# One layer on 8 cores: scan steps of two groups, decay rows from one table, sums of squares as rows

## The chip, the cores and the metric

The kernel runs on the 8 cores of one Trainium2 chip. Each core takes one half (512 tokens) of one of four sequences. The cores do not exchange data: a core of a second half computes again, from the first half's tokens, the state that is carried over. The metric is the device time of the slowest core, in microseconds. The engines are TensorE (PE, with its weight loads PEld), VectorE (DVE), ScalarE (ACT), GpSimd (POOL) and SyncE (SP), which issues all transfers.

## The reference

The layer norm of x (4 x 1024 tokens, 256 wide) feeds a state-space block and a feed-forward block, both added to x. Cut to what matters:

```python
z, xBC, dt = split((xn @ W_in + b_in) * mup_vector)
x, B, C = split(silu(causal_conv4(xBC) + conv_b))   # 32 heads of 64; 8 groups of 32 states
dt = softplus(dt + dt_bias); a = exp(-dt * exp(A_log))
state[t] = a[t] * state[t-1] + dt[t] * x[t] B[t]    # per head
y = state . C + D_param * x
y = y * silu(z)
y = y * rsqrt(mean(y*y over the 256 of a group) + eps) * norm_w
attn = y @ W_out + b_out
probs = softmax(xn @ W_router.T); weights of the two largest of 8 experts
ffn = shared(xn) * sigmoid(xn @ W_sgate.T) + sum_e weight_e * expert_e(xn)
```

## The kernel before

**Stages.** The weights come in as f32 and are split into two f16 parts. The expert stage follows the hand-written list `MAIN`: it mixes the projection and convolution of the previous half and of the own half (20 blocks of 128 channels each) with 17 blocks (NF) of 128 hidden rows of the shared and routed experts. Then comes the scan: 4 chunks (q) of 128 tokens by 8 groups (g) of four heads, 32 steps s = 8q + g. Last comes the tail: gates z, the norm of each group, and the product with W_out.

**Expert block n** (`expert_block`): gate and up products (L570 to L572), then products (L724) that spread the routing weights over the hidden rows. `cmbb` holds the three bf16 parts of the 9 weights per token in 27 rows; a selection matrix picks the row of one part of 32 hidden rows. In a block whose four parts belong to several experts, a product for all 128 rows comes first and further products on 32 columns overwrite the parts that differ.

**Scan step s on PE.** `diff(s + 2)` (L782, L783) builds the differences of the decay sums, a gate block `z` in eight steps, then `mix(s)`: the carried part with two products (L820, four records) and the part within the chunk with four products, each on 64 columns of the array (L826, eight records). At fixed steps other work is put behind it: `chunk_decay` (L763, 16 products on 32 columns each, 96 rows deep), `c_times_b` (L774), `states` (L807, 32 columns), `x_tokens` (L792), `b_tokens` (L798), and for the gate weights `gram`, `spread` and later `turn_result` (L836 transposes).

**The other engines in a step.** ACT takes the exponentials (`decays`, L1148) into `lb`, of which there are two. DVE first takes the result of step s (`take_y`, L1704), then multiplies the decays of step s + 2 with C.B (`weigh`, L1693) into `mb`, of which there are two. DVE also scales x by dt (`steps_x`, L1612), updates the states (L1680, L1682), splits the gate weights (L1397) and scales them (`scale`, L1384 to L1391 and L1755). POOL spreads the state over a block diagonal (L1270), masks C (L1301) and scales C by the decay (L1309).

**Banks.** PSUM has two accumulation banks, a ring of three for what ACT reads (`ring_a`) and a ring of three for what DVE reads (`ring_d`). Both rings are written out as lists in the order of use; a slot waits until its former content has been read.

**Tail.** DVE multiplies y by the gate (`gate_y`, L1713) and, for blocks 1, 3, 5 and 7, squares it (L1716); ACT squares the others (L1194). POOL adds the two squared blocks of a group (`add_pair`, L1336), PE sums over channels with the squares as weights and a single column of ones (`square_sum`, L948, 8 records a group, 16 for the last), DVE scales (L1720), POOL takes the power -1/2 (L1340). PE multiplies with W_out, two groups of products for each g (L958), and DVE adds each share times its root (L1737). The last product waits for nothing else.

Of the kernel before, what the change touches and what calls it, by code (L numbers as in the profile page):

```python
# [26 lines left out]
P = 128  # L27
# [11 lines left out]
E = 8  # L39
# [6 lines left out]
PARTS = [E] * (I_SH // 32) + [e for e in range(E) for _ in range(I_MOE // 32)] + [E + 1 + i for i in range(E * TAIL // 32)]  # L46
EPS = 1e-5
# [20 lines left out]
Z_GRAM_AT, Z_SCALE_AT, Z_SPLIT_AT = 5, 6, (7, 8, 12, 13)  # L68
# [6 lines left out]
GATES_AT = Q * G - 3  # L75
# [78 lines left out]
def ring_d():  # L154
# [13 lines left out]
    for s in range(Q * G):  # L168
        q, g = divmod(s, G)
        out.append(("y", s))  # L170
        if s == 0:
            out.append(("bt", 0))
        if s == Z_GRAM_AT:
            out.append(("gram", WZ))
        if s == Z_SCALE_AT:
            out.append(("spread", WZ))
        if s in TOTAL_AT:
            out.append(("ot", TOTAL_AT[s]))
        if q + 1 < Q:
            out += {2: [("st", q), ("xt", q + 1, 0)], 4: [("xt", q + 1, 1)], 6: [("xt", q + 1, 2)],  # L180
                    7: [("xt", q + 1, 3)]}.get(g, [])
        if q + 2 < Q and g == 5:
            out.append(("bt", q + 1))
# [16 lines left out]
def layer_program(nc, x, w_x, w_z, w_small, w_gu, w_out, w_down, par, rows, constf, constb, c_rows, out):  # L200
    ctx = ExitStack()
    with ctx:
# [43 lines left out]
        o = 2 * P  # L246
        sel = {}
        for n in (H, E + 1):
            sel[n] = cb[0:3 * n, o:o + n]
            o += n  # L250
        seltail = cb[0:3 * (E + 1), o:o + P]
# [40 lines left out]
        cmbb = sb("cmbb", [96, TT], BF16)  # L292
        cumb = sb("cumb", [96, TT], BF16)
# [46 lines left out]
        tap_scale, tap_bias = early(NCONV), early(NCONV)  # L340

# [4 lines left out]
        cm = carve(G * P).rearrange("p (g i) -> p g i", g=G)  # L346
# [3 lines left out]
        lb = [carve(4 * P) for _ in range(2)]  # L350
        mb = [carve(4 * P) for _ in range(2)]
# [59 lines left out]
        s_cb = sem("s_cb")  # L411
        s_raw_x = [sem(f"s_raw_x{i}") for i in range(CHUNKS)]
# [67 lines left out]
        s_pair = Signal(sem("s_pair"), list(range(G - 1)))  # L480
        s_gs = Signal(sem("s_gs"), list(range(G)))
# [29 lines left out]
        def _(sp):  # L511
# [11 lines left out]
            sp.dma_start(cb[:, :], constb.bitcast(BF16)).then_inc(s_cb, 16)  # L523
            for k in range(CHUNKS):
                sp.wait_ge(s_lo_x[k], 1)
            sp.dma_start(raw_down_flat, w_down).then_inc(s_raw[WDOWN], 16)

            sp.wait_ge(s_silu.sem, s_silu.at(2 * NB - 1))
# [23 lines left out]
        def _(pe):  # L552
# [156 lines left out]
            def expert_block(n):  # L709
# [13 lines left out]
                def weights_onto(rows, pick):  # L723
                    return mm(b[rows, :], pick, cmbb[0:3 * (E + 1), :], start=True, stop=True, skip_group_check=True)  # L724

                parts = PARTS[4 * n:4 * n + 4]
                if parts[0] > E:
                    o = 32 * (parts[0] - E - 1)
                    last = weights_onto(slice(0, m), seltail[:, o:o + m])
                else:  # L730
                    last = weights_onto(slice(0, P), sel[E + 1][:, parts[0]:parts[0] + 1].broadcast_to([3 * (E + 1), P]))
                    for j, part in enumerate(parts):
                        if part == parts[0]:
                            continue
                        if part > E:
                            pick = seltail[:, 32 * (part - E - 1):32 * (part - E)]
                        else:
                            pick = sel[E + 1][:, part:part + 1].broadcast_to([3 * (E + 1), 32])
                        last = weights_onto(slice(32 * j, 32 * j + 32), pick)
                last.then_inc(d_full.sem, 1)  # L740
# [16 lines left out]
            def chunk_decay(q, b):  # L757

                eo = a_slot(("E", q, b))
# [52 lines left out]
            def mix(s):  # L812
# [6 lines left out]
                for pr in range(2):  # L819
                    mm(b[:, span(pr)], sbd[:, g, pr * P:(pr + 1) * P], crep[:, g, :], start=pr == 0, stop=False,  # L820
                       skip_group_check=True)
                pe.wait_ge(s_m.sem, s_m.at(s))
                for pr in range(2):
                    for e in range(2):
                        h = 2 * pr + e
                        last = mm(b[HP * e:HP * (e + 1), span(pr)], xd[:, (4 * g + h) * HP:(4 * g + h + 1) * HP],  # L826
                                  mb[s % 2][:, span(h)], start=False, stop=True, skip_group_check=True)
# [26 lines left out]
            for what, p in MAIN:  # L854
# [6 lines left out]
                if what == "small":  # L861
                    small_products()
                    pe.wait_ge(s_cb, 16)
# [36 lines left out]
            for s in range(Q * G):  # L900
# [7 lines left out]
                mix(s)  # L908
                if s == 0:
# [10 lines left out]
                if q + 1 < Q:  # L920
                    if g == 2:
                        states(q)
                    if g in (2, 4, 6):
                        x_tokens(q + 1, g // 2 - 1)
# [5 lines left out]
                    if g == 7:  # L930
                        x_tokens(q + 1, 3)
# [3 lines left out]
            def square_sum(g):  # L935

                squares = [sz[2 * g]]
                if g < G - 1:
                    pe.wait_ge(s_pair.sem, s_pair.at(g))
                else:  # L940
                    pe.wait_ge(s_sq.sem, s_sq.at(NX - 1))
                    squares.append(sz[2 * g + 1])
                if g % GH == 0:
                    pe.wait_ge(s_m.sem, s_m.at(G * (Q - 1) + g + GH - 1))
                for q in range(Q):
                    k = q * GH + g % GH
                    for part in squares:
# [913 lines left out]
```

## Time and profile before

| | |
|---|---|
| time, median of 3 runs | 372.41 us (372.26 to 374.31) |
| the profiled execution | 374.32 us |
| its span on the slowest core (core 1) | 372.5 us |
| spans of the eight cores | 365.7 to 372.5 us |
| PE / DVE / ACT / POOL busy | 321.5 / 272.6 / 200.2 / 124.6 us |
| chain that ended last | PE 51%, DVE 21%, ACT 4%, POOL 2% |

The busy share of an engine is an average over the stages. The chain is followed back from the last instruction, each time to what released it. The span runs from the first to the last instruction; the execution's own time has 1.8 us around it. Matmul records overlap, so the distance between two starts, and not a record's own duration, is the time that it costs PE.

### The profile page before, as it was taken

The numbers are of one execution on the slowest core, as the hardware profiler recorded it, in microseconds if no ns is written. First come the engines' busy times: TensorE is split into PE (matmuls) and PEld (weight loads), VectorE is DVE, ScalarE is ACT, GpSimd is POOL, SyncE is SP. The second block draws the span as 40 slices with busy tenths as digits, with TensorE's granted clock in tenths as the row PEclk, the third lists the DMA queues.
The fourth block names the chain that finished last, engine by engine and source line by source line (L and its number), as shares of the span: only waits on it lengthen the run. The fifth ranks groups of instructions, "written<-read, shape, count | busy, mean of one in ns | idle before, by whom it ended". The sixth has DMA issues, their size and how long they took to land.

```text
span 372.5 us, 6608 instructions; the slowest of 8 cores (365.7 to 372.5 us)
## 1 busy us (share of the span) xinstructions
PE 321.5 (86%) x2565; PEld 209.0 (56%) x2565; DVE 272.6 (73%) x527; ACT 200.2 (54%) x363; POOL 124.6 (33%) x99
## 2 busy tenths in 40 slices
PE   0647959858499996999999799998999999997996
PEld 0517624424165653643444356886878877576985
DVE  2287389889788959979999945769899635983343
ACT  1292191383947793768785644445665567861000
POOL 1155304133532143084335233432445220445200
PEclk9966998998789999899999989998999999998999
DMA  7991520000000000001000055107110010000001
GB/s 191 327 332 71 166 75 0 0 1 2 0 3 0 2 2 1 2 1 57 2 0 0 0 139 202 31 3 255 30 30 15 19 29 0 2 0 0 2 0 56
DMA packets 7934, 19.05 MB, mean 51 GB/s; under 512 B 992, under 2 KB 5600, under 8 KB 7008
## 3 DMA queue, kind: packets, MB, share of 16 engines
q1 hardware_dynamic: 7904, 18.65, 15.8%
q8 instruction: 20, 0.33, 0.4%
q14 instruction: 10, 0.08, 0.1%
HBM read 17.59 MB, written 1.05 MB: 50 GB/s over the span
## 4 chain that ended last, share of the span: by engine, by line
PE 51%; DVE 21%; ACT 4%; issue 4%; POOL 2%; DVEq 0%; ACTq 0%; POOLq 0%
PE bank L958 7%; DVE arena L1501 6%; PE bank L570 6%; PE bank L572 6%; PE bank L571 6%; PE bank L826 5%; PE bank L820 4%; DVE xbc L1713 3%; PE bank L671 3%; PE bank L774 2%; PE bank L782 2%; PE bank L792 2%; DVE late L1501 2%; PE bank L783 2%; DVE hist L1514 1%
## 5 line engine op out<-in xcount | busy, mean ns | idle before, releaser
L1501 DVE SCALAR_TENSOR_TENSOR arena<-arena,parm 128x512 f32<-128x512 f32 x87 | 67.0, 816 | 3.1 <-ACT arena L1018 2.5
L1148 ACT ACTIVATE arena<-bank,da 128x128 f32<-128x128 f32 x128 | 36.5, 371 | 31.9 <-PE bank L783 25.1
L1016 ACT ACTIVATE arena<-bank,ev_bias,ev_scale 128x512 f32<-128x512 f32 x29 | 22.4, 780 | 31.7 <-PE bank L572 18.0
L1704 DVE SCALAR_TENSOR_TENSOR xbc<-xbc,parm,bank 128x128 f32<-128x128 f32 x64 | 19.3, 344 | 20.4 <-PE bank L826 20.1
L958 PE MATMUL bank<-gu_l,xbc 128*128 128x256 f32 x128 | 31.1, 405 | 0.0
L1261 POOL TENSOR_TENSOR arena<-arena 128x512 f16<-128x512 f32 (+1 forms) x9 | 15.3, 1696 | 39.7 <-ACT arena L1080 39.7
L1737 DVE SCALAR_TENSOR_TENSOR wd_l<-bank,gv,wd_l 128x256 f32<-128x256 f32 x32 | 13.9, 479 | 19.9 <-PE bank L958 17.8
L958 PEld LDWEIGHTS bank<-gu_l,xbc 128*128 128x128 f32 x128 | 25.8, 204 | 4.0
L570 PE MATMUL bank<-xh,gu_h 128*128 128x512 f16 (+1 forms) x68 | 26.4, 389 | 1.6 <-DVE arena L1601 1.2
L571 PE MATMUL bank<-xl,gu_h 128*128 128x512 f16 (+1 forms) x68 | 26.4, 388 | 0.0
L572 PE MATMUL bank<-xh,gu_l 128*128 128x512 f16 (+1 forms) x68 | 26.4, 388 | 0.0
L820 PE MATMUL bank<-arena 128*128 128x128 f32 x128 | 21.4, 291 | 1.8 <-DVE arena L1612 1.8
L570 PE MATMUL bank<-late,wx_h 128*128 128x512 f16 (+1 forms) x40 | 16.0, 406 | 7.7 <-DVE wx_l L1397 4.9
L1601 DVE SCALAR_TENSOR_TENSOR arena<-bank,in_scale,arena 128x512 f32<-128x512 f32 (+1 forms) x17 | 12.6, 744 | 13.1 <-issue 5.6
L1693 DVE TENSOR_TENSOR arena<-arena,bank 128x512 f32<-128x512 f32 x32 | 21.7, 681 | 0.6 <-PE bank L774 0.6
L1309 POOL TENSOR_TENSOR arena<-arena 128x512 f32<-128x512 f32 x8 | 11.1, 1386 | 31.6 <-ACT arena L1136 31.6
L826 PE MATMUL bank<-arena 128*64 128x128 f32 x256 | 21.5, 290 | 0.0
L1501 DVE SCALAR_TENSOR_TENSOR late<-late,parm 128x512 f32<-128x512 f32 x27 | 20.0, 741 | 0.0
L820 PEld LDWEIGHTS bank<-arena 128*128 128x128 f32 x128 | 17.9, 196 | 3.7 <-DVE arena L1612 2.2
L1270 POOL TENSOR_TENSOR arena<-sc,cf 128x1024 f32<-128x1024 f32 x8 | 15.2, 1902 | 13.9 <-PE bank L826 13.9
L620 PE MATMUL bank<-xbc 128*128 128x128 bf16 (+1 forms) x110 | 10.5, 256 | 10.6 <-DMA xbc<-w_x 10.5
L1261 POOL TENSOR_TENSOR late<-arena,late 128x512 f16<-128x512 f32 x8 | 12.1, 1522 | 21.8 <-ACT late L1080 21.8
(253 smaller groups left out, 824.3 us busy)
## 6 DMA issues: line engine op xcount, KB each, us to landing
xbc<-w_x SPq DMA_DIRECT2D x4, 640.0 KB, 10.6
xbc<-w_down SPq DMA_DIRECT2D x1, 2176.0 KB, 10.5
arena<-c_rows SPq DMA_DIRECT2D x32, 64.0 KB, 2.1
gu_h<-w_z SPq DMA_DIRECT2D x1, 2048.0 KB, 9.1
gu_l<-w_out SPq DMA_DIRECT2D x1, 2048.0 KB, 8.9
xbc<-w_gu SPq DMA_DIRECT2D x1, 1152.0 KB, 22.1
arena<-x SPq DMA_DIRECT2D x2, 512.0 KB, 9.0
xbc<-w_gu SPq DMA_DIRECT2D x1, 1024.0 KB, 15.1
```

What stands on the lines that cost most here:

```text
L570: mm(o, wh, rh, start=start, stop=False)
L571: mm(o, wh, rl, start=False, stop=False)
L572: return mm(o, wl, rh, start=False, stop=stop)
L820: mm(b[:, span(pr)], sbd[:, g, pr * P:(pr + 1) * P], crep[:, g, :], start=pr == 0, stop=False, skip_group_check=True)
L826: last = mm(b[HP * e:HP * (e + 1), span(pr)], xd[:, (4 * g + h) * HP:(4 * g + h + 1) * HP], mb[s % 2][:, span(h)], start=False, stop=True, ...
L958: last = mm(b[:, j * D:(j + 1) * D], xbc[:, n, span(2 * k + j)], wo[:, n, :], start=n == 2 * g, stop=n == 2 * g + 1)
L1016: ins = fn(u[n % RU][:, TAPS - 1:UW], b[:, :], ACT.Identity, bias=ev_bias[:, j:j + 1], scale=ev_scale[:, j:j + 1])
L1148: ins = fn(lb[s % 2][:, span(h)], b[:, span(h)], ACT.Exp, bias=da_own[:, q, 4 * g + h:4 * g + h + 1])
L1261: gp.tensor_tensor(hl[f % DOWN_LAG][0:m, :], hin[f % 2][0:m, :], hh[f % DOWN_LAG][0:m, :], ALU.subtract).then_inc(s_hl.sem, 1)
L1501: ins = v.scalar_tensor_tensor(a, uu[:, j:j + TT], w, a, ALU.mult, ALU.add)
L1693: v.tensor_tensor(mb[s % 2].rearrange("p (h i) -> p h i", h=4), lb[s % 2].rearrange("p (h i) -> p h i", h=4), acc_bank[g // 4][:, span(k)] ...
L1704: ins = v.scalar_tensor_tensor(xx, xx, d_par[:, 2 * g + k:2 * g + k + 1], b[:, span(k)], ALU.mult, ALU.add)
```

## The change

- The scan takes two steps at a time on PE: in an odd step s it does the carried parts of s - 1 and s, then the parts within the chunk of s - 1 and s. `diff` stays in every step. What stood behind even steps moves to odd ones: `states` from g = 2 to 3, `x_tokens` from g = 2, 4, 6, 7 to 3, 5, 5, 7, `b_tokens(0)` to step 1, the scale of the gate weights from step 6 to 7, their splits to steps 9, 9, 11 and 13 on DVE. `lb` and `mb` have four buffers each. DVE weighs s + 2 before it takes s.
- `chunk_decay` uses a table `heads` of 96 x 128 selections per group: one product of 128 columns for four of 32. SP loads it behind the last projection of the previous half.
- `cmbb` has 96 rows (the lower ones zero) in place of 27, and seven mixed expert blocks take one product with a table `pick` that SP loads behind the constants.
- The sums of squares: POOL squares blocks 1, 3, 5, 7; nothing is added beforehand. PE multiplies a column of ones, spread over 32 columns, with 512 columns of squares, four groups on four column tiles, the two blocks of a group accumulated; DVE copies the rows, PE turns them (four transposes), DVE scales.

```diff
-Z_GRAM_AT, Z_SCALE_AT, Z_SPLIT_AT = 5, 6, (7, 8, 12, 13)
+Z_GRAM_AT, Z_SCALE_AT, Z_SPLIT_AT = 5, 7, (7, 8, 10, 12)
+STATES_AT, X_AT = 3, {3: [0], 5: [1, 2], 7: [3]}
...
-                parts = PARTS[4 * n:4 * n + 4]
-                if parts[0] > E:
...
+                first = PARTS[4 * n]
+                if n in MIXED:
+                    chosen = pick[:, MIXED.index(n), :]
+                elif first > E:
+                    chosen = seltail[:, 32 * (first - E - 1):32 * (first - E - 1) + m]
                 else:
...
+                    chosen = sel[E + 1][:, first:first + 1].broadcast_to([KB, P])
+                mm(b[0:m, :], chosen, cmbb[:, :], start=True, stop=True).then_inc(d_full.sem, 1)
...
                     g = 4 * b + r
-                    for h in range(4):
-                        e = mm(eo[S * h:S * (h + 1), span(r)], sel[H][:, 4 * g + h:4 * g + h + 1].broadcast_to([96, S]),
-                               cumb[:, span(q)], start=True, stop=True, skip_group_check=True)
+                    e = mm(eo[:, span(r)], head_of[:, g, :], cumb[:, span(q)], start=True, stop=True)
...
-                mix(s)
-                if s == 0:
+                if s % 2 == 0:
+                    continue
+                carried(s - 1)
+                carried(s)
+                within(s - 1)
+                within(s)
+                if s == 1:
                     b_tokens(0)
...
+            def square_sums(k):
+
+                pe.wait_ge(s_m.sem, s_m.at(G * (Q - 1) + GH * k + GH - 1))
+                for e in range(2):
+                    if k == 0 and e:
+                        pe.wait_ge(s_odd.sem, s_odd.at(GH - 1))
+                    for g in range(GH * k, GH * (k + 1)):
+                        if k or e == 0:
+                            pe.wait_ge(s_sq.sem, s_sq.at(2 * g + e))
+                        r = S * (g % GH)
+                        last = mm(acc_bank[k][r:r + S, :], one[:, 0:1].broadcast_to([P, S]), sz[2 * g + e], start=e == 0,
+                                  stop=e == 1, skip_group_check=True)
+                last.then_inc(s_rows, 1)
+
+            def turn_sums(k):
+
+                pe.wait_ge(s_taken, k + 1)
                 for q in range(Q):
...
+                    last = nc.tensor.transpose(acc_bank[k][:, span(q)], sum_rows[k][:, span(q)], ident)
+                last.then_inc(s_gs, 1)
...
+            for n in range(Z_AHEAD, NX):
+                if n == Z_AHEAD + 5:
+                    square_sums(0)
+                if n == Z_AHEAD + 7:
+                    turn_sums(0)
                 gate_input(n)
...
+                if g == 1:
+                    square_sums(1)
+                if g == 2:
+                    turn_sums(1)
...
+            for n in range(1, Z_AHEAD, 2):
+                pool.wait_ge(s_y.sem, s_y.at(n))
+                gp.tensor_tensor(sz[n], xbc[:, n, :], xbc[:, n, :], ALU.mult).then_inc(s_odd.sem, 1)
             group_roots(0)
...
             for s in range(Q * G):
                 q, g = divmod(s, G)
-                take_y(s)
                 if s + 2 < Q * G:
                     weigh(s + 2)
+                take_y(s)
...
+            gate_y([Z_AHEAD, Z_AHEAD + 1])
+            take_sum_rows(0)
+            gate_y([Z_AHEAD + 2, Z_AHEAD + 3])
             group_squares(0)
+            gate_y([Z_AHEAD + 4, Z_AHEAD + 5])
             gate_y([NX - 2, NX - 1])
```

## Rows read from the trace of the kernel before

**Rows 1.** The page: the chain that ended last, and the group of take_y.
```profile
PE 51%; DVE 21%; ACT 4%; issue 4%; POOL 2%; DVEq 0%; ACTq 0%; POOLq 0%
...
L1704 DVE SCALAR_TENSOR_TENSOR xbc<-xbc,parm,bank 128x128 f32<-128x128 f32 x64 | 19.3, 344 | 20.4 <-PE bank L826 20.1
```

**Rows 2.** Stretches: us, busy PE, PEld, DVE, ACT, POOL; clock, DMA, GB/s.
```profile
147.70:181.00 33.30, 33.30 (x199) 16.26 (x200) 29.67 (x51) 23.43 (x38) 14.76 (x14) 0.93 0.05 17
181.00:213.00 32.00, 30.14 (x145) 13.43 (x143) 30.91 (x47) 23.93 (x40) 11.44 (x12) 1.00 0.00 1
...
229.30:251.10 21.80, 21.80 (x334) 18.92 (x331) 15.91 (x37) 10.63 (x35) 7.74 (x7) 1.00 0.11 36
251.10:261.10 10.00, 8.19 (x86) 6.43 (x83) 8.94 (x15) 5.68 (x15) 2.91 (x3) 0.83 0.68 238
261.10:283.60 22.50, 22.49 (x316) 18.19 (x318) 21.55 (x50) 13.47 (x39) 10.72 (x8) 1.00 0.09 25
```

**Rows 3.** PE, instructions in order, in the scan: start, us, engine, line, operation.
```profile
259.91 0.66 PE L820 MATMUL bank<-arena 128*128 128x128 f32 x4
260.50 0.66 PE L826 MATMUL bank<-arena 128*64 128x128 f32 x8
261.09 1.10 PE L807 MATMUL bank<-arena 128*32 128x64 f32 x64
```

**Rows 4.** PE, instructions in order, around expert block 5.
```profile
107.72 0.38 PE L571 MATMUL bank<-xl,gu_h 128*128 128x512 f16 x1
107.93 0.38 PE L572 MATMUL bank<-xh,gu_l 128*128 128x512 f16 x1
108.25 0.70 PE L724 MATMUL bank<-cmbb,cb 27*128 27x512 bf16 x3
108.88 0.39 PE L570 MATMUL bank<-arena,wd_h 128*128 128x512 f16 x1
```

**Rows 5.** Constants: issue, PE behind the small products, KB and landing.
```profile
10.32 1.89 SPq L523 DMA_DIRECT2D cb<-constb  x1
...
41.33 0.47 PE L631 MATMUL bank<-late,one 128*128 128x128 f32 x2
...
cb<-constb SPq DMA_DIRECT2D x1, 106.2 KB, 20.9
```

**Rows 6.** PE, instructions in order, around one chunk decay.
```profile
303.09 0.41 PE L763 MATMUL bank<-cumb,cb 96*32 96x128 bf16 x16
303.43 1.16 PE L774 MATMUL bank<-arena,xbc 128*128 128x128 f32 x8
304.43 0.22 PE L782 MATMUL bank<-cb 128*128 128x128 bf16 x1
...
304.89 0.38 PE L570 MATMUL bank<-xh,late 128*128 128x512 f16 x1
```

**Rows 7.** PE's wait in the scan, with what released it.
```profile
253.11 0.71 PE L820 MATMUL bank<-arena 128*128 128x128 f32 x4 [1.81 <-DVE arena L1612]
```

**Rows 8.** PE in the tail, in order, and DVE's last share.
```profile
337.67 1.05 PE L948 MATMUL bank<-one,wx_l 128*128 128x1 f32 x8 [2.42 <-POOL wx_l L1336]
338.59 5.39 PE L958 MATMUL bank<-gu_l,xbc 128*128 128x256 f32 x16
...
344.62 3.70 PE L958 MATMUL bank<-gu_l,xbc 128*128 128x256 f32 x16
...
369.14 0.88 DVE L1737 SCALAR_TENSOR_TENSOR wd_l<-bank,gv,wd_l 128x256 f32<-128x256 f32 x2 [0.85 <-PE bank L958]
```

**Rows 9.** DVE and POOL in the tail: duration in ns as min/median/max.
```profile
L1336 POOL TENSOR_TENSOR wx_h<-wx_h x2: 1727/1786/1845, 321.6 to 323.4; 128x512 f32<-128x512 f32 x2
L1336 POOL TENSOR_TENSOR wx_l<-wx_l x2: 1258/1261/1264, 328.1 to 336.4; 128x512 f32<-128x512 f32 x2
...
L1713 DVE TENSOR_TENSOR xbc<-xbc,wx_l x5: 679/1458/1753, 321.6 to 329.8; 128x512 f32<-128x512 f32 x5
...
L1340 POOL TENSOR_TENSOR gv<-gv,half x2: 2907/3098/3288, 333.1 to 351.2; 128x16 f32<-128x16 f32 x2
```

More of the change, by code:

```diff
@@ L46 @@
 PARTS = [E] * (I_SH // 32) + [e for e in range(E) for _ in range(I_MOE // 32)] + [E + 1 + i for i in range(E * TAIL // 32)]
+MIXED = [n for n in range(NF) if PARTS[4 * n] <= E and len(set(PARTS[4 * n:4 * n + 4])) > 1]
 EPS = 1e-5
@@ L179, in ring_d @@
         if q + 1 < Q:
[L180 to L181 removed]
+            if g == STATES_AT:
+                out.append(("st", q))
+            out += [("xt", q + 1, r) for r in X_AT.get(g, [])]
         if q + 2 < Q and g == 5:
@@ L197, in banks_in_turn, with layer_program @@
     return bank_of, before
-def layer_program(nc, x, w_x, w_z, w_small, w_gu, w_out, w_down, par, rows, constf, constb, c_rows, out):
+def layer_program(nc, x, w_x, w_z, w_small, w_gu, w_out, w_down, par, rows, constf, constb, picks, heads, c_rows, out):
     ctx = ExitStack()
@@ L345, in layer_program @@
         at[0] = G * 4 * HP
-        cm = carve(G * P).rearrange("p (g i) -> p g i", g=G)
+        cm_flat = carve(G * P)
+        cm = cm_flat.rearrange("p (g i) -> p g i", g=G)
+        sum_rows = [cm_flat[:, k * TT:(k + 1) * TT] for k in range(2)]
         eb = carve(G * P).rearrange("p (g i) -> p g i", g=G)
@@ L349, in layer_program @@
         at[0] = top
-        lb = [carve(4 * P) for _ in range(2)]
-        mb = [carve(4 * P) for _ in range(2)]
+        more = xs[0:4]
+        lb = [carve(4 * P) for _ in range(2)] + more[0:2]
+        mb = [carve(4 * P) for _ in range(2)] + more[2:4]
         at[0] = high
@@ L479, in layer_program @@
         s_odd = Signal(sem("s_odd"), list(range(GH)))
-        s_pair = Signal(sem("s_pair"), list(range(G - 1)))
-        s_gs = Signal(sem("s_gs"), list(range(G)))
+        s_rows = sem("s_rows")
+        s_taken = sem("s_taken")
+        s_gs = sem("s_gs")
         s_gv = Signal(sem("s_gv"), [0, 1])
@@ L929, in _ @@
                         c_times_b(q + 1, 0)
[L930 to L944, printed above, removed]
-                for q in range(Q):
-                    k = q * GH + g % GH
-                    for part in squares:
-                        last = mm(acc_bank[g // GH][:, k:k + 1], part[:, span(q)], one[:, 0:1], start=part is squares[0],
-                                  stop=part is squares[-1], skip_group_check=True)
-                last.then_inc(s_gs.sem, 1)
+            def square_sums(k):
[12 more added lines that the diff above has]
+                pe.wait_ge(s_taken, k + 1)
+                for q in range(Q):
+                    last = nc.tensor.transpose(acc_bank[k][:, span(q)], sum_rows[k][:, span(q)], ident)
+                last.then_inc(s_gs, 1)
             def times_w_out(g, k):
@@ L1846 @@
     constb = np.concatenate([np.eye(P), np.where(i[:, None] > i, -32768.0, 0.0)] + sel + [tail], axis=1)
-    constb = np.ascontiguousarray(constb.astype(f).view(np.uint32) >> 16).astype(np.uint16)
+    picks = []
+    for n in MIXED:
+        for part in PARTS[4 * n:4 * n + 4]:
+            at = 32 * (part - E - 1)
+            picks.append(tail[:, at:at + 32] if part > E else np.repeat(sel[1][:, part:part + 1], 32, axis=1))
+    picks = np.concatenate(picks, axis=1)[:3 * H]
+    heads = np.repeat(sel[0], S, axis=1)[:3 * H]
+    constb, picks, heads = [np.ascontiguousarray(a.astype(f).view(np.uint32) >> 16).astype(np.uint16) for a in (constb, picks, heads)]
     shared = {"w_x": np.ascontiguousarray(w_x), "w_z": flat(on_p(w_in[:, :DS])), "w_small": np.ascontiguousarray(on_p(w_small)),
               "w_gu": np.ascontiguousarray(w_gu), "w_out": flat(on_p(L0_attn_W_out)), "w_down": flat(on_p(down))}
-    consts = {"rows": rows, "constf": constf, "constb": constb}
+    consts = {"rows": rows, "constf": constf, "constb": constb, "picks": picks, "heads": heads}
     per_core = [{"x": tokens[c], **shared, "par": np.concatenate(par + [np.full((P, 1), c % 2, f)], axis=1), **consts}
```

120 lines of the change are left out of this document (52 added, 68 removed).

## The prediction

> **What bounds the kernel now.** I read the page first, then busy time by stretch, then single instructions on TensorE (PE), then the chain of waits. The page says that PE is busy for 86% of the span and makes half of the chain (51%) [rows 1]. The table by stretch shows where that share is a bound [rows 2]. Late in the expert stage PE is busy throughout from 147.7 to 181, and then DVE (VectorE) for 30.91 of 32 us; before that the chain of waits goes through PE up to 130 us and through ScalarE (ACT) and DVE for the 17 us behind. In the scan (229.3 to 317.2) PE never rests, except around 251 us. But DVE is nearly full from 251.1 to 283.6 (8.94 of 10.0 and 21.55 of 22.5 us): there a faster PE soon meets DVE. In the tail PE is the bound, with one hole.
>
> What a reader should see inside the scan is that PE pays for changes of shape. Four f32 records of L820 from 259.91 to 260.50 take 0.59 us, though eight of L774 take 1.00 with a slow first one, or 0.11 each once running; then eight of L826 (64-column tiles, two at a time) take 0.59 to the next start [rows 3, 6]. So 0.44 us of each 0.59 is work; what is left is 0.15 going into the tiles and 0.15 coming out and restarting f32. The 27-row products of L724 show the same: 0.31 from L572 to them against 0.22 between full f16 products, and 0.31 out again [rows 4].
>
> **The change, part by part.**
>
> *Mixed blocks and 96 rows.* MIXED is seven blocks (5, 6, 9, 10, 11, 14, 15). Block 5 now goes from 107.93 (L572) to 108.88 (the next L570): 0.95 us [rows 4]. Without the second set of products and without the change of tile it is two steps of 0.215, 0.43: minus 0.51 per mixed block. Other blocks lose only the two changes of tile, 0.20. On the chain of PE stand blocks 5, 6, 9, 10, 11 and, late, 16: 5 x 0.51 + 0.20 = 2.75. Blocks 12 to 15 run under a full DVE and 7, 8 before a wait for ACT, so they gain nothing. Bounds 0 (DVE, 29.67 of 33.3 us, takes over) and 2.75; I take 2.3, nearer the top, as the chain names L724 itself.
>
> *The table DMAs.* PE waits for `pick` at 41.33, after L607. The constants before it are issued at 10.32 and land 20.9 us later, at 31.2; `pick` is 172 KB behind them [rows 5]. That leaves 10 us of cover; I take 0, and as upper bound the longest landing there (20.9 us from an issue near 12) does not reach 41 either, so 0 too. `heads` is issued by SP once the last previous-half block is projected, some 80 us before its reader; what SP has behind it (c_rows) waits for later work anyway. A memset of 96 x 512 on POOL comes while POOL waits for the statistics. Both 0.
>
> *Chunk decay.* 16 products on 32-column tiles take 0.34, then L774 needs 1.00 where eight running ones take 0.89 [rows 6]. Four full ones are 4 x 0.058 = 0.23 (eight L782/L783 go from 304.43 to 304.89), and L774 then restarts with 0.05: minus 0.16, eight times, 1.3.
>
> *Two groups per step.* Sixteen times, one visit to the tiles (0.15 + 0.10) and one restart of f32 (0.05) go: 16 x 0.30 = 4.8. Against that, the pair takes two of three banks at once. After the pair with `xt` 1 and 2 and `bt`, the third needs take_y(2k+1): DVE must do 0.60 + 0.68 + 0.60 us (take_y's pair of 0.344 overlaps to 0.60 [rows 1], weigh as a gate of 0.68 [rows 9]) while PE has 1.3 us of transposes. That is 0.65 waiting, and about 0.2 after the states; over three chunks (bt only in two) some 2.0. Bounds 0 (DVE ahead) and 1.3 in each of twelve pairs (rival 5). At 253.11 L820 waited 1.8 us for L1612, which stood behind the scale of the gate weights [rows 7], and the granted clock of 251.1 to 261.1 is 0.83, a part of it at 1.2 GHz: about 3.7 us lost. The new order gives `xt` 3 another place and DVE two splits of 1.28 in a row at step 9, with take_y and add_result behind; so I expect the same loss in another place, gain 0 (bounds: 2 more lost, or the 3.7 won back). The scan: -4.8 - 1.3 + 2.0 = -4.1.
>
> *The tail.* T is the end of the scan. Before, from T (317.2, the end of the last L826) to DVE's last share at 369.14 are 51.9 us [rows 8]: eight gate blocks 8 x 1.295 = 10.4, 128 records of L958 at 0.216 (sixteen in 3.70 us, of which 0.1 is their start and 0.16 the last one's tail) = 27.6, 72 of L948 at 0.11 = 8.0, holes 0.6 + 2.4, and the rest, some 2.6, lower granted clock after the hole and late (5.39 against 3.70 us for the same 16 records). Those holes are waits for POOL's sums, and the second is POOL's root of 3.29 us in front of the sum [rows 9]. After: the squares enter PE unsummed, 512 columns on four 32-column tiles. L958 has 0.216 for a record of 256 columns, so 0.43 for 512; two records per product, two rounds: 1.7, with 0.3 for the changes of tile 2.0, twice 4.0. Four-wide concurrency is what L807 shows: 64 records in 1.10 us [rows 3]. Turning the rows is four transposes, eight f32 records at 0.11 and a start of 0.05: 0.95, twice 1.9.
>
> Here a DVE op meets POOL. Gates that take 0.68 alone take up to 1.75 and POOL's sums 1.73 to 1.85 instead of 1.26, when both work on SBUF [rows 9]: they take turns. POOL now squares blocks 1, 3, 5, 7, each as soon as its gate is done: 4 x 1.26 alternating with gates of 0.60 and the last take_y ends near T + 10. PE comes to the sums after five gate blocks, T + 6.5, does the even half until T + 8.2 as ACT delivers, and waits: about 2.5 us more than the work. A hole of about this size lowered the clock twice before, so I add 1.7. Sum 10.4 + 27.6 + 4.0 + 1.9 + 2.5 + 1.7 + 0.9 (the late clock) = 49.0 against 51.9: -2.9. The copy of the rows on DVE (about a gate's 0.68) and POOL's root lie under PE's next products (three banks of L958, 5.2 us, before the first share is needed). If POOL is late by its whole list the tail gains nothing; without hole and clock fall it gains 7.
>
> The Trainium skill, SBUF — State Buffer, section "Who interferes with whom", calls this pair of ports an exclusive lock: the loser blocks for the whole instruction. It speaks against moving squares to POOL; by it my T + 10 stands, and if it did not hold T + 8 would do and the wait be 1 us. By that rule, the trace agrees (1.75 us is about 1.1 of waiting and the 0.68 of a gate alone).
>
> The Trainium skill, TensorE: Matmul & The Clock Gate, section "Measured speedup vs the span model", has three 32-column products at 2.38 times, not 3; as an estimate from it each round of sums would be a quarter longer, 0.9 us in all. The rows of L724 (three tiles started within 0.01 us) do not show such a loss.
>
> **Sum.** -2.3 - 4.1 - 2.9 = -9.3. The profiled execution took 374.3 us (span 372.5 and 1.8 around it), the median of three is 372.4; the profiled one is at the top of the runs. I take the difference off the median: 363.1.
>
> **The rivals.**
> 1. DVE becomes the bound of the middle of the scan. For: 21.55 of 22.5 us. Against: the chunk before has 15.91 of 21.8 [rows 2]. The scan then gains nothing: 363.1 + 4.1 = 367.2.
> 2. No new holes: banks never wait, the wait at 253 and its clock fall are gone too (3.7), and the POOL squares are in time (2.5 + 1.7). At most 363.1 - 2.0 - 3.7 - 4.2 = 353.2; with half of it, 358. For: DVE loses four squares and weighs ahead. Against: its work around steps 7 to 9 is the same.
> 3. The change does not do what it says: the 0.15 belongs to each new group of products (a wait, a first weight load), not to the change of tile. Then pairing and 96 rows save little: 363.1 + 4.8 + 1.5 = 369.4. Against: L774 after L763 and L792 after L826 have it without a wait.
> 4. The sums of squares with 512 f32 columns are not concurrent: 16 x 2 x 0.43 = 13.7 in place of 3.4: 373.4. Against: L807 runs four wide.
> 5. Slower: in each of the twelve pairs of the first three chunks, PE's second `within` waits for weigh(2k+1), which stands in DVE's queue behind take_y(2k-2) and the step's extras. Price take_y 0.60 + weigh 0.68 = 1.28, 15.4 in all: 378.5. It decides once those extras exceed PE's lead of 2.9 - 1.9 = 1.0 us in every pair. For: splits of 1.28, states of 1.3. Against: PE has extras in the same steps, and DVE rests 5.9 of 21.8 us in the first chunk.
>
> **How the numbers follow.** Forecast 0.53 (own range 359.5 to 366.5), rival 1 0.17, rival 2 0.15, rival 3 0.05, rival 4 0.05, rival 5 0.05. The range 356 to 370 leaves out rivals 4 and 5 and the better part of 2. About 1% (3.7 us) is what can be told from no change here. Faster by more: 0.51 + 0.14 + 0.15 = 0.80; same: rivals 3 and 4, the rest of 1 and 2 points of the forecast, 0.15; slower 0.05.
>
> **What would show it.** The L724 line's successor takes 0.22 to its neighbours. From the first `carried` to the end of `within` a pair takes 2.05 us, not 2.36. Scan about 84 us, its waits at the step with `bt` and around step 9 to 11. In the tail a PE wait for POOL's squares of 2 us, then L958 without a hole. I am wrong if PE waits for DVE in most pairs, if the sums of squares take 3.4 us a half, or if the scan keeps its 88 us.

## The result, and the profile after

The changed kernel takes 360.48 us (median of 4 runs, 359.91 to 361.6), the kernel before 373.34 in the same session: a ratio of 0.966 [0.9617, 0.9703]. It is 12.9 us faster; forecast were 9.3, to 363.1. In a second session it was 11.2 us (371.36 to 360.12, "after, again" below). Some executions of a kernel are slowed on a whole die, at a lower clock; the ratios leave these out, and where one of them moves the median the fastest run is given. The profiled execution took 361.6 us, 359.8 of it the span of its slowest core (5). Its page, of which the first lines answer to the table of before and the last to [rows 1]:

```profile
PE 307.8 (86%) x2423; PEld 200.1 (56%) x2423; DVE 271.9 (76%) x525; ACT 198.2 (55%) x363; POOL 125.3 (35%) x97
...
PE 50%; DVE 21%; issue 4%; ACT 4%; POOL 1%; DVEq 0%; ACTq 0%; POOLq 0%
```

PE is busy 13.7 us less (321.5 to 307.8), at the same 86% of a shorter span, and the others keep their work. Cut at the same two places in both traces, the start of the first product of `c_times_b` and the start of the last product within a chunk, and up to the start of DVE's last share, the medians of the eight cores are:

| kernel | ratio to before | scan starts | scan | tail |
|---|---|---|---|---|
| before | 1 | 226.1 | 88.9 | 51.0 |
| after | 0.966 [0.9617, 0.9703] | 223.7 | 86.7 | 44.7 |
| after, again | 0.9693 [0.9679, 0.9708] | 223.1 | 86.6 | 44.3 |

So the stages give 2.4, 2.2 and 6.3 us, 3.0, 2.3 and 6.7 by the second run of after. The prediction had 2.3, 4.1 and 2.9.

**Expert stage.** PE in order around block 5, against [rows 4] (start, us, engine, line, operation; a distance between starts is what a record costs):

```profile
107.22 0.38 PE L588 MATMUL bank<-xh,gu_l 128*128 128x512 f16 x1
107.44 0.38 PE L746 MATMUL bank<-cmbb,late 96*128 96x512 bf16 x1
107.66 0.38 PE L586 MATMUL bank<-arena,wd_h 128*128 128x512 f16 x1
```

L746 is 0.22 from both neighbours: 0.44 us in place of 0.95. The waits of PE from 145 us to the scan (released by, total, times, longest) show that not all of it reaches the end. First before, then after, last "after, again":

```profile
PE bank L570 <- ACT out_t L1041: 2.9, 1, 2.9
PE bank L792 <- ACT xbc L1073: 2.5, 1, 2.5
...
PE bank L586 <- ACT out_t L1059: 3.3, 1, 3.3
PE bank L798 <- DVE arena L1611: 2.7, 1, 2.7
PE bank L586 <- DVE arena L1611: 1.0, 2, 0.8
PE bank L746 <- DVE arena L1611: 0.4, 1, 0.4
...
PE bank L746 <- DVE arena L1611: 1.5, 1, 1.5
```

The two long waits were there before, 0.4 and 0.2 us shorter. The others are new, and go to DVE. Together PE waits 5.4 us before, 7.4 after and, with 0.5 for ACT, 9.0 in "after, again".

**Scan.** PE in order, in the second chunk's first pairs (core 5):

```profile
236.27 1.11 PE L826 MATMUL bank<-arena 128*128 128x128 f32 x8
237.30 1.09 PE L837 MATMUL bank<-arena 128*64 128x128 f32 x16
238.33 2.01 PE L636 MATMUL bank<-gu_h 128*128 128x128 bf16 x32
...
241.06 0.38 PE L804 MATMUL bank<-cf,xbc 128*128 128x128 f32 x2
241.27 0.39 PE L770 MATMUL bank<-cumb,late 96*128 96x128 bf16 x4
241.50 1.11 PE L780 MATMUL bank<-arena,xbc 128*128 128x128 f32 x8
242.45 0.22 PE L788 MATMUL bank<-cb 128*128 128x128 bf16 x1
...
250.59 0.66 PE L847 MATMUL bank<-cf,out_t 128*128 128x128 f32 x4 [1.24 <-DVE arena L1622]
...
258.45 0.66 PE L847 MATMUL bank<-cf,out_t 128*128 128x128 f32 x4 [2.59 <-DVE wd_l L1735]
259.56 1.22 PE L813 MATMUL bank<-arena 128*32 128x64 f32 x64 [0.46 <-DVE xbc L1714]
```

The pair goes from 236.27 to 238.33: 2.06 us. The chunk decay (L770) costs 0.23. But PE now waits 1.24 + 2.59 + 0.46 us, and 0.49 once more ahead of `b_tokens` (L804): 4.8 on this core, against 1.81 before [rows 7]. On four of the other cores the last wait is 1.1; the medians of the eight cores are 5.3 and 1.8. The table by stretch (us, busy PE, PEld, DVE, ACT, POOL; clock, DMA, GB/s) puts the holes where DVE is full, as [rows 2] had it:

```profile
247.00:260.00 13.00, 8.60 (x123) 7.25 (x123) 10.98 (x20) 7.84 (x20) 7.56 (x5) 1.00 0.72 197
260.00:281.00 21.00, 20.50 (x248) 17.66 (x238) 20.48 (x48) 12.03 (x37) 8.39 (x6) 0.92 0.06 14
```

DVE and POOL in the hole that ends at 258.45:

```profile
253.99 3.81 DVE L1407 SCALAR_TENSOR_TENSOR late<-gu_h,up_s,late 128x1024 f16<-128x1024 f32 x2
257.72 0.68 DVE L1735 TENSOR_TENSOR wd_l<-wd_l,bank 128x512 f32<-128x512 f32 x1
...
254.82 3.88 POOL L1320 TENSOR_TENSOR arena<-xbc,cf 128x512 f32<-128x512 f32 x2
```

The two splits of step 9 stand in a row, and they take 3.81 us beside POOL; one alone takes 1.27. The Trainium skill, SBUF — State Buffer, section "Who interferes with whom", has DVE and GpSimd take their common ports in turns, whole instructions at a time. By that rule, the trace agrees (3.81 is 2.54 of work and 1.27 of waiting). `add_result` (L1735) frees the bank for the second turned result only after them. Then the granted clock falls to 1.2 GHz for a while: 0.92 over the 21 us of the last stretch above, 1.7 us lost. All eight cores have this fall; before, five of eight had one here.

**Tail.** PE in order, then DVE, then POOL; the last product of the scan ends at 311.96 (T):

```profile
318.47 1.06 PE L959 MATMUL bank<-wx_h,one 128*32 128x512 f32 x6
319.12 1.04 PE L959 MATMUL bank<-wx_l,one 128*32 128x512 f32 x2
319.69 0.62 PE L959 MATMUL bank<-wx_h,one 128*32 128x512 f32 x2
...
320.96 0.39 PE L586 MATMUL bank<-xh,late 128*128 128x512 f16 x1
...
323.56 0.60 PE L967 MATMUL bank<-cf,arena 128*128 128x128 f32 x4
324.00 0.38 PE L586 MATMUL bank<-xh,late 128*128 128x512 f16 x1
...
311.09 2.49 DVE L1723 TENSOR_TENSOR xbc<-xbc,wx_h 128x512 f32<-128x512 f32 x4
...
312.52 3.40 POOL L1355 TENSOR_TENSOR wx_h<-xbc 128x512 f32<-128x512 f32 x2 [11.32 <-DVE xbc L1723]
...
318.60 1.04 POOL L1355 TENSOR_TENSOR wx_l<-xbc 128x512 f32<-128x512 f32 x1 [0.63 <-DVE xbc L1723]
...
318.44 0.63 ACT L1212 ACTIVATE wx_l<-xbc 128x512 f32<-128x512 f32 x1
```

The last row is ACT's. The sums of the first half take 2.49 us; a turn takes 0.44 (323.56 to 324.00). POOL ends its last square at 319.64, T + 7.7, and the products of the odd squares start 0.05 us later, at 319.69. But this sets nothing back: the first half ends with the fourth column tile, whose first product (319.12) waited for the square of block 6 that ACT ends at 319.07, 0.65 us behind the other three. The second half has no such wait. Here it is in "after, again", where no core has a lowered clock at this place:

```profile
331.71 0.62 PE L959 MATMUL bank<-wx_l,one 128*32 128x512 f32 x1
...
332.16 0.59 PE L959 MATMUL bank<-wx_l,one 128*32 128x512 f32 x1
...
333.02 0.59 PE L959 MATMUL bank<-wx_l,one 128*32 128x512 f32 x1
...
333.56 2.64 PE L976 MATMUL bank<-gu_l,xbc 128*128 128x256 f32 x11
```

These are 1.85 us, in rounds of four that start 0.43 to 0.45 apart. (In the first run's profile, core 5, they take 2.08 (332.89 to 334.97), under a granted clock of 0.81 from 330 to 334 us.) No product with W_out waits, and no core's clock falls to 1.2 GHz from T until the last products, where seven of eight did before: four of them behind the hole of [rows 8], and three, whose hole there is under 0.8 us long, some 9 us earlier.

### The profile page after: what moved, and what is told of

The parts are those of the page before. It is cut to its first block, busy times and chain, and to the rows that moved or that the text cites. A ratio compares the mean times of both kernels' runs of the same rounds, so it can differ in the third digit from the quotient of the medians.

```text
span 359.8 us, 6317 instructions; the slowest of 8 cores (356.3 to 359.8 us)
## 1 busy us (share of the span) xinstructions
PE 307.8 (86%) x2423; PEld 200.1 (56%) x2423; DVE 271.9 (76%) x525; ACT 198.2 (55%) x363; POOL 125.3 (35%) x97
## 4 chain that ended last, share of the span: by engine, by line
PE 50%; DVE 21%; issue 4%; ACT 4%; POOL 1%; DVEq 0%; ACTq 0%; POOLq 0%
PE bank L976 8%; DVE arena L1511 7%; PE bank L586 7%; PE bank L587 6%; PE bank L588 6%; PE bank L837 4%; PE bank L826 3%; PE bank L687 2%; DVE late L1511 2%; PE bank L798 2%; PE bank L780 2%; PE bank L788 2%; PE bank L789 2%; DVE hist L1524 2%; DVE arena L1611 1%
## 5 line engine op out<-in xcount | busy, mean ns | idle before, releaser
L1511 DVE SCALAR_TENSOR_TENSOR arena<-arena,parm 128x512 f32<-128x512 f32 x87 | 71.5, 868 | 0.5 <-ACT arena L1036 0.5
L586 PE MATMUL bank<-xh,gu_h 128*128 128x512 f16 (+1 forms) x68 | 28.1, 414 | 2.5 <-DVE arena L1611 2.4
L1166 ACT ACTIVATE late<-bank,da 128x128 f32<-128x128 f32 x64 | 17.8, 379 | 20.1 <-PE bank L789 20.1
L976 PE MATMUL bank<-gu_l,xbc 128*128 128x256 f32 x128 | 28.8, 386 | 0.0
L588 PE MATMUL bank<-xh,gu_l 128*128 128x512 f16 (+1 forms) x68 | 28.0, 412 | 0.0
L1611 DVE SCALAR_TENSOR_TENSOR arena<-bank,in_scale,arena 128x512 f32<-128x512 f32 (+1 forms) x17 | 12.7, 744 | 13.1 <-issue 5.1
L1280 POOL TENSOR_TENSOR late<-arena,late 128x512 f16<-128x512 f32 x8 | 14.6, 1825 | 17.8 <-ACT late L1098 17.8
L1166 ACT ACTIVATE arena<-bank,da 128x128 f32<-128x128 f32 x64 | 17.9, 389 | 4.9 <-PE bank L789 4.9
L1116 ACT ACTIVATE arena<-bank,down_s 128x512 f32<-128x512 f32 (+1 forms) x17 | 11.6, 685 | 12.4 <-DVE down_s L1401 7.2
L586 PE MATMUL bank<-xh,wx_h 128*128 128x512 f16 x40 | 15.3, 384 | 3.3 <-ACT out_t L1059 3.3
L826 PE MATMUL bank<-arena 128*128 128x128 f32 x128 | 18.1, 283 | 0.1
## 6 DMA issues: line engine op xcount, KB each, us to landing
xbc<-w_x SPq DMA_DIRECT2D x4, 640.0 KB, 10.4
```

Source lines behind the costliest of these rows:

```text
L586: mm(o, wh, rh, start=start, stop=False)
L588: return mm(o, wl, rh, start=False, stop=stop)
L976: last = mm(b[:, j * D:(j + 1) * D], xbc[:, n, span(2 * k + j)], wo[:, n, :], start=n == 2 * g, stop=n == 2 * g + 1)
L1166: ins = fn(lb[s % 4][:, span(h)], b[:, span(h)], ACT.Exp, bias=da_own[:, q, 4 * g + h:4 * g + h + 1])
L1280: gp.tensor_tensor(hl[f % DOWN_LAG][0:m, :], hin[f % 2][0:m, :], hh[f % DOWN_LAG][0:m, :], ALU.subtract).then_inc(s_hl.sem, 1)
L1511: ins = v.scalar_tensor_tensor(a, uu[:, j:j + TT], w, a, ALU.mult, ALU.add)
```

## The experiments

The theory to test is the prediction's: PE saves by fewer changes of tile and by sums that run four wide, and pays in waits for DVE; the rivals are its own. Each kernel is the changed one with the edit shown. Its line numbers can shift by a few. The stages, and PE's waits in the scan where a total is given, are medians over the eight cores of the profiled execution, read against "after, again" (223.1, 86.6, 44.3; waits 5.3).

### The change again

> The changed kernel once more, as the yardstick of the next three. Both theories: 360.5 us, within 1.5 of it. Which cores see the lower clock at what time may differ, the waits of TensorE in scan steps 7 to 11 (4.1 us in two holes) must not.

Measured: 360.12 us, ratio 0.9693 [0.9679, 0.9708]; the two long waits of the scan are the same to 0.1 us on all eight cores (1.25 and 2.59, together 3.8). The one ahead of `b_tokens` is not: 0.5 us on one core, 0.9 to 1.1 on the others.

### The order inside a pair

```diff
                 carried(s - 1)
-                carried(s)
                 within(s - 1)
+                carried(s)
                 within(s)
```

> Steps still take two groups, with the same buffers, the same neighbours and the same order on the other engines; only TensorE does carried, within, carried, within. Theory (the price is on each change between the full array and 64-column tiles, 0.30 us a pair): a pair takes 2.36 us again, 16 x 0.30 = 4.8 on a TensorE-bound path, less what hides under the holes of steps 7 to 11 (three pairs): about +4, so 364.5. Rival (the 0.15 belongs to the wait and first load of each group of products): nothing changes, 360.5, and the pair stays at 2.0.

Measured: 363.56 us, 0.9791 [0.9773, 0.9808]; the scan takes 90.4, 3.8 us more. PE in order:

```profile
235.63 0.66 PE L826 MATMUL bank<-arena 128*128 128x128 f32 x4
236.22 0.66 PE L837 MATMUL bank<-arena 128*64 128x128 f32 x8
...
238.04 2.01 PE L636 MATMUL bank<-gu_h 128*128 128x128 bf16 x32
```

The same 24 records take 2.41 us in place of 2.06. Only the order differs, so the price is on going from one array shape to the other and back: rival 3 falls. Of 16 x 0.35 = 5.6 the scan shows 3.8, as the slower PE waits less: 3.9 us in place of 5.3, most of it in front of the first turned result (0.39 in place of 1.25). That leaves 4.2; the last 0.4 stay open.

### Mixed blocks and 27 rows as before

```diff
-                mm(b[0:m, :], chosen, cmbb[:, :], start=True, stop=True).then_inc(d_full.sem, 1)
+                    last = weights_onto(slice(0, P), sel[E + 1][:, parts[0]:parts[0] + 1].broadcast_to([KB, P]))
+                    for j, part in enumerate(parts):
...
+                        last = weights_onto(slice(32 * j, 32 * j + 32), one_of)
```

> Selections again 27 rows deep and mixed blocks with products for the parts that differ; the tables are still loaded. Theory: each block takes 0.20 more, a mixed one 0.51, of which blocks 5, 6, 9, 10, 11 and 16 stand on the chain: the scan starts 2.3 to 2.75 us later, 363. Rival (VectorE and ScalarE bound the expert stage, the gain came from elsewhere): 360.5 to 361, the scan starts where it does now.

Measured: 363.25 us, 0.9778 [0.9762, 0.9793]; the scan starts at 226.6, 3.5 us later. Part of that is the clock. Core 0 from 209 to 219 us, first of this kernel:

```profile
209.00:219.00 10.00, 7.52 (x34) 4.07 (x35) 6.02 (x9) 3.19 (x6) 1.66 (x3) 0.83 0.37 79
```

Then of "after, again":

```profile
209.00:219.00 10.00, 7.42 (x54) 4.73 (x55) 7.04 (x11) 4.80 (x8) 5.60 (x4) 1.00 0.38 84
```

All eight cores have the 0.83 here (a stretch at 1.2 GHz in it, 1.7 us lost), in "after, again" one of eight, in the first run of after three, before six. Seven cores more are 1.5 us on average; the products themselves are, by the difference, the other 2.0. All eight cores of this kernel also have a fall behind the wait for ACT at 146 us, and none in "after, again"; it costs nothing at the end of the stage. Every core of "after, again" waits 1.5 us for DVE at 174 (L746, above), and no core here does.

### One product, but 27 rows

```diff
-                mm(b[0:m, :], chosen, cmbb[:, :], start=True, stop=True).then_inc(d_full.sem, 1)
+                mm(b[0:m, :], chosen[0:3 * (E + 1)], cmbb[0:3 * (E + 1), :], start=True, stop=True).then_inc(d_full.sem, 1)
```

> Only the depth of the selections: 27 rows again, mixed blocks still one product from their table. Theory (the change of row tile costs 0.10 in and 0.10 out at each of 17 blocks; six of them on the chain): 6 x 0.2 = 1.2 later scan start, 361.3. Rival (the gain of the expert stage is the second set of products alone): 360.1, the spacing of L746 stays 0.22.

Measured: 360.81 us, 0.9705 [0.9683, 0.9727]; the scan starts at 223.2, as with 96 rows. PE in order at block 5 (from 145 to 213 one wait for DVE's L1611 is left, 0.2 us):

```profile
106.68 0.38 PE L588 MATMUL bank<-xh,gu_l 128*128 128x512 f16 x1
106.99 0.38 PE L746 MATMUL bank<-cmbb,late 27*128 27x512 bf16 x1
107.31 0.39 PE L586 MATMUL bank<-arena,wd_h 128*128 128x512 f16 x1
```

The 0.31 and 0.32 are back, 0.2 us a block, and the stage does not become longer: PE would have waited for DVE. The 96 rows free PE and give no time; the stage's gain is the second set of products, and the fall of the clock at 211 us, which two of eight cores have here and eight of eight with that second set.

### Chunk decay on four tiles

```diff
-                    e = mm(eo[:, span(r)], head_of[:, g, :], cumb[:, span(q)], start=True, stop=True)
+                    for h in range(4):
+                        e = mm(eo[S * h:S * (h + 1), span(r)], sel[H][:, 4 * g + h:4 * g + h + 1].broadcast_to([96, S]),
```

> The decay rows again by 16 products on 32-column tiles; the table is still loaded. Theory: 0.16 us each, eight times, 1.3, of which one or two lie under the holes: 361.2. Rival (four at a time on tiles costs no more than four full ones): 360.1, unchanged.

Measured: fastest run 361.33 us, 0.974 [0.9637, 0.9844]; the scan takes 87.7, 1.1 us more. PE in order:

```profile
240.32 0.38 PE L806 MATMUL bank<-cf,xbc 128*128 128x128 f32 x2
240.64 0.41 PE L771 MATMUL bank<-cumb,cb 96*32 96x128 bf16 x16
...
241.97 0.22 PE L790 MATMUL bank<-cb 128*128 128x128 bf16 x1
```

From L806 to L790 are 1.65 us against 1.39 (241.06 to 242.45) with one product of 128 columns: 0.26 each, of which 0.10 is the way into the tiles, which the prediction left out of this term. Seven times 0.26 is 1.8; PE waits 0.6 us less (4.7 in place of 5.3), and the scan shows the rest.

### The sums of squares as before

```diff
-            def square_sums(k):
-                        last = mm(acc_bank[k][r:r + S, :], one[:, 0:1].broadcast_to([P, S]), sz[2 * g + e], start=e == 0,
+            def square_sum(g):
+                        last = mm(acc_bank[g // GH][:, k:k + 1], part[:, span(q)], one[:, 0:1], start=part is squares[0],
...
+            def add_pair(g):
```

> The tail of before (sums of pairs on GpSimd, 72 products with the squares as weights) behind the new scan. Theory (the tail's gain is its products, 8.0 against 5.9 us, and the holes of 0.6 and 2.4 us with the fall of the clock behind them): from the end of the scan to the last share 51.9 us again, 7.4 more, 368. Rival (the tail got faster because the pairing lets VectorE start the gates sooner): the tail takes at most 47, the time at most 363.

Measured: 367.09 us, 0.9879 [0.9862, 0.9896]; the tail takes 51.5, 7.2 us more, and nothing else moves. PE in order, and its waits in the tail:

```profile
331.23 1.05 PE L961 MATMUL bank<-one,wx_l 128*128 128x1 f32 x8 [2.42 <-POOL wx_l L1350]
332.15 5.39 PE L971 MATMUL bank<-gu_l,xbc 128*128 128x256 f32 x16
...
PE bank L961 <- POOL wx_l L1350: 2.7, 2, 2.4
```

The hole of 2.42 us and the 5.39 us for sixteen records are those of [rows 8]. Seven cores have this hole, with the fall of the clock behind it; the eighth has the fall 8 us earlier and no such hole. The tail's gain is the sums: 2.8 us of PE's work (8.0 against 2.49 + 1.85 + 2 x 0.44 = 5.2), 2.7 of waits, 1.7 of clock; together the 7.2.

### All squares on DVE

```diff
-                gp.tensor_tensor(sz[n], xbc[:, n, :], xbc[:, n, :], ALU.mult).then_inc(s_odd.sem, 1)
+                        v.tensor_tensor(sz[n], xbc[:, n, :], xbc[:, n, :], ALU.mult).then_inc(s_odd.sem, 1)
```

> Squares of blocks 1, 3, 5, 7 on VectorE again, right behind each gate, as in the kernel before; the sums as rows stay. Theory (VectorE and GpSimd take turns on SBUF, so a square on GpSimd holds VectorE 1.26 us where its own takes 0.60): the last odd square is done earlier, about T + 6.0 instead of T + 7.7 (T: end of the scan), the first sums of squares take 2.0 and not 2.5 us, 359.7. Rival (moving four squares off VectorE is what keeps the tail free of holes): the gates come 2.4 us later and the sums wait: 361.5 or more.

Measured: fastest run 361.07 us, no ratio; the tail takes 44.3. DVE's last square runs from 318.94 us and PE's sums go from 318.69 to 321.20, 2.51 us. They are done at about the same point as by POOL, T + 7.5, and cost PE the same. The squares' place costs nothing. The theory's 2.0 for these sums did not come, and neither did the rival's wait: with the squares on DVE the odd products start 0.05 us behind the last square too (319.69), and the half ends, as with POOL, with the fourth tile, which waits for ACT.

### The splits and the added results spread out

```diff
-Z_GRAM_AT, Z_SCALE_AT, Z_SPLIT_AT = 5, 7, (7, 8, 10, 12)
-TOTAL_AT = {9: 0, 11: 1}
+Z_GRAM_AT, Z_SCALE_AT, Z_SPLIT_AT = 5, 7, (7, 10, 12, 14)
+TOTAL_AT = {19: 0, 21: 1}
```

> One difference: the splits of the gate weights on VectorE come at steps 9, 11, 13, 15 (not 9, 9, 11, 13), on ScalarE at 7, 10, 12, 14, and the two added results at steps 19 and 21 (not 9 and 11), where VectorE has room. Theory (the holes of 1.5 and 2.9 us at steps 9 and 11 and the fall of the clock behind them are VectorE's queue and the bank of the turned result): both holes and the fall go, 3 to 5 us, 356 to 357. Rival (VectorE's whole work between steps 7 and 15 is the bound, wherever its pieces stand): the holes move to steps 11 to 15, 359.5 to 361.

Measured: fastest run 358.11 us, 0.9674 [0.9597, 0.975]; the scan takes 85.3. That is short of the theory's 356 to 357. PE in order, its longest waits:

```profile
257.82 0.71 PE L826 MATMUL bank<-arena 128*128 128x128 f32 x4 [1.55 <-DVE sc L1692]
...
268.75 0.39 PE L586 MATMUL bank<-xh,late 128*128 128x512 f16 x1 [1.78 <-DVE late L1407]
```

Both old holes are gone, and two others of 1.55 and 1.78 us stand for them: the carried part waits for the states (L1692), the first gate block for the last split. No core's clock falls in the scan any more (1.7 us), which is all that the scan gains (1.3).

### The splits alone

```diff
-Z_GRAM_AT, Z_SCALE_AT, Z_SPLIT_AT = 5, 7, (7, 8, 10, 12)
+Z_GRAM_AT, Z_SCALE_AT, Z_SPLIT_AT = 5, 7, (7, 10, 12, 14)
```

> Only the splits are apart (VectorE at 9, 11, 13, 15; ScalarE at 7, 10, 12, 14); the added results stay at steps 9 and 11. Theory (two splits in a row, 3.8 us beside GpSimd, hold the bank that the second turned result needs): the 2.9 us hole shrinks to about 1, without a fall of the clock, 357.5 to 358.5. Rival (the turned results hold the bank whatever the splits do): less than 1 us, 359.5 to 360.5.

Measured: 358.82 us (357.98 to 360.24), 0.9672 [0.9597, 0.9748]; the scan takes 84.9. PE in order:

```profile
249.22 0.65 PE L847 MATMUL bank<-cf,out_t 128*128 128x128 f32 x4 [1.25 <-DVE arena L1622]
```

The 2.59 us go with the splits alone: they were the cause of that hole. The 1.25 stays, as it waits for `steps_x`, which stands in DVE's queue behind the scale, and so does the 1.78 at the first gate block. No fall of the clock in the scan either.

### Splits at 9, 11, 13, 13, and the scale later

```diff
-Z_GRAM_AT, Z_SCALE_AT, Z_SPLIT_AT = 5, 7, (7, 8, 10, 12)
-TOTAL_AT = {9: 0, 11: 1}
+Z_GRAM_AT, Z_SCALE_AT, Z_SPLIT_AT = 5, 7, (7, 9, 11, 12)
+TOTAL_AT = {19: 0, 21: 1}
```

> As the kernel with spread work, but the splits on VectorE at steps 9, 11, 13, 13, so that the last one is early enough for the first gate block. Theory (the 2.0 us hole at 268.7 of that run is TensorE waiting for the last split before its first gate block): it goes, a scan of 83.5 us against 85.3 there and 86.6 in the changed kernel, 357. Rival (VectorE's total work up to step 15 is what TensorE waits for): a hole of the same size earlier, scan 85, 358.5.

Measured: fastest run 358.75 us, no ratio; the scan takes 84.2, the shortest of all, between the 83.5 of the theory and the 85 of the rival. The wait at the first gate block is gone, that for the states stays:

```profile
259.34 0.71 PE L826 MATMUL bank<-arena 128*128 128x128 f32 x4 [1.55 <-DVE sc L1692]
```

Then the scale of the evicted gates (`ev_scale`) was moved as well:

```diff
                     scale(WZ)
+                if s == 13:
                     link(v.tensor_scalar(ev_scale[:, 0:NX], mup[:, 0:NX], down_s[:, WZ:WZ + 1], None, ALU.mult))
```

> As x9, and the 128 x 16 scale of the gate factors (1.28 us on VectorE beside a spread on GpSimd) moved from step 7 to step 13. Theory (it stands in front of step 9's weigh and take): about 1 us off a hole near step 9, 356. Rival (it takes 1.28 us only because GpSimd holds the SBUF port, and that time is lost whoever comes next): within 0.5 us of x9.

Measured: 357.6 and 358.49 us, 0.9626 [0.9598, 0.9655]; the scan takes 84.5. The scale's place gives nothing over the last kernel, as the rival had it. Its interval lies below that of "after, again", each against its own runs of before: some 2.4 us less than the change. It is the lowest ratio here, but the intervals of the two kernels with spread splits are wide and contain it.

### Single steps

```diff
-                carried(s - 1)
                 carried(s)
-                within(s - 1)
                 within(s)
```

with all that the pairs had moved (`states`, `x_tokens`, `b_tokens`, scale, splits, the order of weighing and taking) back at its old place.

> The changed kernel with single steps: TensorE, VectorE and the ring in the order of the kernel before, splits and scale at the steps of before; 96 rows, table of decay rows and sums as rows stay. Theory (pairs save 4.8 us and pay about 3.5 for holes that replace the one of 1.8 us with its clock fall): scan 87.6 against 86.6, 361.2. Rival (pairing is worth its full 4.8, the holes are those of before): scan 91, 364.5.

Measured: 361.97 us, 0.9728 [0.9709, 0.9747]; the scan takes 87.0 and the tail 44.9. PE's wait is the one of [rows 7]:

```profile
250.01 0.71 PE L823 MATMUL bank<-arena 128*128 128x128 f32 x4 [1.81 <-DVE arena L1617]
```

The clock falls in the scan on one core of eight. So the pairing, worth 16 x 0.30 = 4.8 us of PE's work, leaves 0.4 us in the scan and about 1.3 in all (0.0035 of 372 by the ratios). It brought 2.6 more of waits (5.3 against 2.7) and the fall of the clock on seven cores more, 1.5 on average: 4.1. Another 0.3 us of the scan stays unexplained.

## Why the prediction was right, and where it was not

**Mixed blocks and 96 rows: -2.3, measured -2.4 and -3.0.** The 0.51 per mixed block is exact (0.95 to 0.44). The 0.20 of the other blocks is there in PE's order and not in the time. The term came out by two parts of which it had one: the second set of products gives 2.0 (with the fall of the clock at 146 us left out, which costs nothing), and the fall at 209 to 214 us, which six cores had before and three (in the second run one) have after, gives 3/8 x 1.7 = 0.6 (1.1).

**Table loads: 0.** Neither added a wait.

**Chunk decay: -1.3.** The four products take 0.23 as forecast. Each of the eight is worth 0.26 and not 0.16, as the way into the tiles was left out; of the seven inside the scan, 1.8, part goes into longer waits, and undoing it costs 1.1.

**Pairs: -4.8 + 2.0, with the wait of [rows 7] to come back elsewhere.** The price of the tile holds: 2.05 us were forecast for a pair, 2.06 measured, 2.41 interleaved. The place held too (steps 9 to 11). The size of the waits is the step that failed. The prediction had 0.65 at each `bt` and 0.2 after the states, and otherwise the same 1.8 us as before, all in one place. There are 1.25 and 2.59 at the two turned results, 0.46 after the states and 0.5 to 1.1 at one `bt`: by the medians 5.3 - 1.8 = 3.5 in place of 2.0. And the clock falls on eight cores instead of five, 3/8 x 1.7 = 0.6 on average. With the decay's 1.8, -4.8 - 1.8 + 3.5 + 0.6 = -2.5, measured -2.2 and -2.3. So the pairs, forecast to give 2.8, give 0.4 in the scan. The prediction saw two splits in a row at step 9, but priced them at 1.28 each; beside POOL's two masks they take 3.81. (The 3.7 us that it put on the old wait and its fall add up to 3.5, 1.81 and 1.7, by its own rows.)

**Tail: -2.9, measured -6.3 and -6.7.** The mis-sized step is the stall of 2.5 us for POOL's squares and the 1.7 of clock behind it. POOL was forecast to end near T + 10. It ends at T + 7.7, as DVE has the first four gates done (311.09 to 313.58) before it takes the last results of the scan, and POOL starts at T + 0.6. PE comes to the sums at T + 6.5, as forecast, and loses nothing to the odd squares. The two turns were put at 1.9 and take 0.9: a transpose is one record here, not two. The sums were put at 4.0 and take 2.49 + 1.85 = 4.3, with the 0.4 for ACT's square. 10.4 + 27.6 + 4.3 + 0.9 = 43.2, with 1.1 to 1.5 for the rest, where 49.0 were forecast. The 51.9 of before, from the slowest core, lies 0.9 above the median core's 51.0. The Trainium skill, TensorE: Matmul & The Clock Gate, section "Measured speedup vs the span model", measured three 32-column products side by side at 2.38 times the rate of one. By that rule the rounds would be slower than a single product. The trace disagrees, and the measurement decides: at the full clock four f32 products of 512 columns start every 0.43 to 0.45 us (331.71, 332.16, 332.59, 333.02), and the prediction priced one alone at 0.43.

**The rivals.** Rival 1 (DVE bounds the middle) came half true: of the scan's 4.1 us 1.9 were lost to waits for DVE and the fall of the clock behind them. Of rival 2 the half in the tail came, the half in the scan did not, and splits in other steps bring part of it. Rival 3 falls by the interleaved pair, rival 4 by the sums' 2 us. Rival 5's mechanism, DVE's queue behind its extras, is what the two long waits are, but at two places and not in twelve pairs.

That the time came out inside the range is in part luck: the scan gave 1.9 us less than forecast and the tail 3.4 to 3.8 more.

## To carry to other kernels

Put together what uses the array in one shape: here each excursion to column tiles and back costs 0.30 to 0.35 us, without any wait in the records. When that makes an engine faster, look next at the queue of the engine that it waits for: where VectorE is full, independent pieces (splits, added results) belong one by one into the steps that have room, and two in a row beside GpSimd cost their waiting too. Before you price a stall at the end of a stage, write down what the producer can do before the stage ends: here four gates ran ahead of the last results, and a forecast stall of 2.5 us never came.

## What was not expected of the hardware

**The cost of a hole is its length, plus 1.7 us on some cores and not on others.** Behind PE's hole of 2.59 us at the turned result the clock fell to 1.2 GHz on eight of eight cores, in every kernel that has it. Behind the 2.42 us in the tail it fell on four of the five cores that had the hole before, and on all seven with the old sums; behind 1.81 us in the scan on five before and on one with single steps; behind 1.55 on no core with four splits apart and on one each in the two kernels with splits at 9, 11, 13 and 13; behind 1.78 on none. But the wait for ACT near 146 us, 3.28 long, goes with a fall on only three cores after and on none in "after, again", and the shorter one of 2.87 before and with mixed tiles on eight of eight. So the length does not decide alone, and what does stays open: no run varied the work ahead of a hole. Nor does every fall cost something: the one at 146 us is made good by a later wait for DVE. A forecast does well to count the cores that show the fall, not to read it off one.

**Less depth costs more.** Products 27 rows deep cost 0.31 and 0.32 us to their neighbours, 96 rows deep with zeros 0.22 on both sides, for the same 512 columns.
